# Scoring the first four units of attention in f32 from keys and queries projected into row strips

## The chip, the cores and the metric

One Trainium2 chip, 8 cores. Each core computes one element of the batch with the same program and its own data; the cores exchange nothing. The metric is the device time of one execution, in microseconds, of the slowest core.

## The reference, cut to what matters

```
# x (8, 256, 128), ctx (8, 256, 128), mask (8, 1, 256, 256); 16 heads of 8; all f32
n  = layernorm(x)
qh, kh, vh = split(n @ w_q.T + b_q), split(ctx @ w_k.T + b_k), split(ctx @ w_v.T + b_v)
attn = softmax(qh kh^T / sqrt(8) + mask)          # per head, 256 x 256
x  = x + merge(attn vh) @ w_o.T + b_o
n2 = layernorm(x)
s  = sigmoid(n2 @ router.T); sc = s + e_bias      # 16 experts in 4 groups of 4
# the best 2 groups by the sum of their two best experts, in them the best 4 experts;
# weights s / sum(s) * 2.5
x  = x + sum_e w_e * (silu(n2 gate_e^T) * (n2 up_e^T)) down_e^T + shared MLP(n2)
```

## The kernel before, in words

Every engine has one instruction stream whose order is written out by hand; semaphores tie them together. TensorE (PE) multiplies and transposes, VectorE (DVE), ScalarE (ACT) and GpSimd (POOL) do the rest, SyncE (SP) issues DMAs.

**Loads.** SP loads x, waits for it, and then issues the whole of `middle` (both token tiles of the mask, w_v, b_v, b_o, w_o, the router; 528 KB), the gate/up weights in two parts and the down weights. ACT issues `front` (b_q, b_k, the context transposed, w_k, w_q; 257 KB).

**Start.** PE runs matmuls on zeros (`keep_busy`, L361). `norm_x` on DVE computes the statistics of both token tiles (L834 to L845), waits for one `pow` of POOL for both (L298), and normalizes (L847, L851). PE projects the keys (L366), transposes the normalized x (L401), projects the queries (L407). Each projection is split into a high part (f32r, ACT: L681, L687) and the rest (f32r, DVE: L858, L864). `lay_keys` and `lay_queries` (L377, L378, L391, L394) multiply high and low by 0/1 matrices that place each head's 8 numbers in four copies on a strip of 32 partitions, so that one f32r matmul with 32 rows gives the product of the sums; the copies out of PSUM are `keep_keys` (ACT, L695) and `keep_queries` (the first DVE, L870, the others ACT, L701). Queries come in three parts: tile 0's groups 0 and 1, tile 0's groups 2 and 3, tile 1. `project_v` (L414) and `values` (L876) prepare v.

**Attention.** A unit is two heads of one token tile; there are 16, in 4 quads of 4 units (quads 0 and 1 are tile 0, quads 2 and 3 tile 1). `scores(q)` (L430) fills four PSUM banks for a quad and waits until all maxima of the quad before are taken. For each unit DVE adds the mask and takes the row maxima (`maxima`, L889, two instructions per unit); one of POOL, ACT, DVE subtracts the maxima (`shift`: L304, L708, L897; the string `SHIFT_ON` says which); PE transposes (`turn`, L446, into two banks in turn), ACT takes the exponential (`exps`, L718), PE multiplies with v (`weigh`, L461, two per quad). Then the output of a quad is copied (`keep_o`), turned (`turn_o`, L476), divided by the sums (`over_sums`, L910, L912). Between them ACT and POOL split the gate/up weights (`high_weights` L737, `low_weights` L322).

**End.** Output projection, second layernorm, routing (some 13 small DVE steps for a tile), ten stages of gate/up, silu, weighting, transposing, and the down projection.

PE's order from the first scores on is: scores(0), lay_keys(1), lay_queries(1), turn(0), lay_queries(2), turn(1), scores(1), turn(2), turn(3), weigh(0, 0), weigh(0, 1), turn(4), turn(5), scores(2), turn_o(0), turn(6), ... ACT's: shift(0), keep_keys(1), keep_queries(1), exps(0), keep_queries(2), exps(1), high_weights(0), exps(2), exps(3), shift(5), ... DVE's: maxima(0) to maxima(3), shift(3), values, half_bias, maxima(4) to maxima(7), shift(7), over_sums(0), maxima(8), ...

## Time and profile before

| what | us |
|---|---|
| median of the runs (2 runs: 49.76 and 50.07) | 49.92 |
| the profiled execution's own time | 50.24 |
| span of its slowest core (core 2), first to last instruction | 48.0 |
| spans of its eight cores | 46.4 to 48.0 |
| PE busy in the span | 41.1 (86%) |
| DVE busy | 34.0 (71%) |
| ACT busy | 30.7 (64%) |
| POOL busy | 23.9 (50%) |

The profile shows one core's execution, the slowest one's. The span lies inside the measured time; what is outside is 50.24 - 48.0 = 2.24 us here. The shares of busy time are averages over stages that differ much: in the first fifth DVE does little, between 11 and 29 us it is busy nearly without a gap.

### The profile page before, as it was taken

To read this page: it belongs to the slowest core of one execution; us is meant where nothing else is said; L and a number is where in the kernel's file an instruction comes from. 1 tells how busy PE (TensorE), PEld (TensorE's weight loads), DVE (VectorE), ACT (ScalarE), POOL (GpSimd) and SP (SyncE) were. 2 spreads that over 40 slices of the span, in tenths; PEclk is the share of its full clock that TensorE was granted. 3 is DMA by queue.
4 is the path that set the end of the run, shared out by engine and by line. 5 is a ranking of instruction groups with operands and counts; after the bars stand their busy time and mean duration, and the time that the engine had idled before them with its cause. 6 is when DMAs were issued, how large, how long until landed. Compare 5 with 4: busy or idle time off the path is not lost.

```text
span 48.0 us, 1157 instructions; the slowest of 8 cores (46.4 to 48.0 us)
## 1 busy us (share of the span) xinstructions
PE 41.1 (86%) x383; PEld 31.4 (65%) x383; DVE 34.0 (71%) x169; ACT 30.7 (64%) x75; POOL 23.9 (50%) x36
## 2 busy tenths in 40 slices
PE   2999999197799899979989799999969999979900
PEld 1334467176788577748847587878849789959800
DVE  1008645309999999999999996389996998985020
ACT  0896169006589999997996899933659376084100
POOL 3991500053992979888987998600148000470000
PEclk9999999999999999999999999999999999999999
DMA  0460279899920000000000000000000000001001
GB/s 0 73 229 26 32 246 259 215 287 375 391 119 0 20 0 0 0 0 0 0 14 0 0 0 0 0 7 0 0 0 0 0 0 14 0 0 49 6 0 55
DMA packets 1157, 2.90 MB, mean 60 GB/s; under 512 B 128, under 2 KB 512, under 8 KB 1152
## 3 DMA queue, kind: packets, MB, share of 16 engines
q1 hardware_dynamic: 1008, 2.57, 17.4%
q10 hardware_dynamic: 144, 0.26, 1.5%
q8 instruction: 3, 0.05, 0.4%
q14 instruction: 2, 0.02, 0.1%
HBM read 2.70 MB, written 0.13 MB: 59 GB/s over the span
## 4 chain that ended last, share of the span: by engine, by line
PE 37%; DMA 18%; ACT 16%; DVE 12%; POOL 6%; issue 5%; DVEq 0%; ACTq 0%
DMA mid_sb<-middle 12%; PE ps_t L446 8%; ACT prob L718 8%; DMA x_in<-x 6%; POOL sco L304 4%; PE ps_s L561 4%; PE ps_c L561 4%; PE ps_s L430 3%; DVE sco L889 2%; PE ps_o L546 2%; PE ps_s L526 2%; PE ps_t L546 2%; PE ps_s L522 2%; PE ps_s L523 2%; ACT gate_up_high L737 2%
## 5 line engine op out<-in xcount | busy, mean ns | idle before, releaser
L889 DVE CUSTOM_DVE_ANT_0 sco<-ps_s,mid_sb 128x256 f32<-128x256 f32 x32 | 11.4, 417 | 1.8 <-PE ps_s L430 1.8
L304 POOL TENSOR_TENSOR sco<-sco,mx 128x512 f32<-128x512 f32 (+1 forms) x9 | 8.9, 992 | 2.9 <-DVE mx L889 2.8
L446 PE MATMUL ps_t<-ident,sco 128*128 128x128 f32 x64 | 8.9, 277 | 1.2 <-ACT sco L708 0.7
L718 ACT ACTIVATE prob<-ps_t 128x512 f32<-128x512 f32 (+1 forms) x17 | 9.0, 571 | 1.2 <-PE ps_t L446 1.0
L446 PEld LDWEIGHTS ps_t<-ident,sco 128*128 128x128 f32 x64 | 7.0, 141 | 2.4 <-POOL sco L304 1.2
L322 POOL TENSOR_TENSOR gate_up_low<-gate_up_t,gate_up_high 128x512 fp32r<-128x512 f32 (+1 forms) x5 | 7.2, 1441 | 0.9 <-ACT gate_up_high L737 0.9
L361 PE MATMUL ps_s<-zeros 128*128 128x512 bf16 (+1 forms) x12 | 4.9, 563 | 0.9 <-POOL zeros L282 0.9
L461 PE MATMUL ps_o<-prob,v_ext 128*32 128x128 f32 x128 | 5.0, 278 | 0.3 <-ACT prob L718 0.3
L330 POOL TENSOR_TENSOR hid_w<-hid,e_w 128x256 f32<-128x256 f32 x4 | 2.6, 671 | 5.1 <-DVE hid L1019 5.1
L708 ACT ACTIVATE sco<-sco,mx 128x256 f32<-128x256 f32 x7 | 3.3, 509 | 2.8 <-DVE mx L889 2.8
L749 ACT ACTIVATE g_act<-ps_s,rstd 128x256 f32<-128x256 f32 (+1 forms) x8 | 3.5, 451 | 2.1 <-PE ps_s L526 2.1
L461 PEld LDWEIGHTS ps_o<-prob,v_ext 128*32 128x32 f32 x128 | 3.0, 109 | 1.6 <-ACT prob L718 0.9
L897 DVE TENSOR_TENSOR sco<-sco,mx 128x512 f32<-128x512 f32 x4 | 3.9, 971 | 0.1
L361 PEld LDWEIGHTS ps_s<-zeros 128*128 128x128 bf16 x12 | 1.6, 139 | 3.2 <-issue 2.2
L522 PE MATMUL ps_s<-gate_up_high,x_high 128*128 128x512 f32 (+1 forms) x9 | 3.6, 398 | 0.0
L526 PE MATMUL ps_s<-gate_up_high,x_low 128*128 128x512 f32 (+1 forms) x9 | 3.2, 356 | 0.0
L310 POOL TENSOR_TENSOR rstd<-var,neg_half 128x1 f32<-128x1 f32 x2 | 1.1, 552 | 4.1 <-DVE var L933 4.1
L523 PE MATMUL ps_s<-gate_up_low,x_high 128*128 128x512 f32 (+1 forms) x9 | 3.1, 341 | 0.0
L737 ACT CAST gate_up_high<-gate_up_t 128x512 fp32r<-128x512 f32 (+1 forms) x5 | 2.9, 576 | 0.0
L315 POOL TENSOR_TENSOR x_bias<-x_in,mid_sb 128x256 f32<-128x256 f32 x1 | 0.7, 724 | 4.1 <-DMA mid_sb<-middle 4.1
L889 DVE DVE_READ_ACCUMULATOR2_ANT mx<- 128x1 f32 x32 | 2.6, 81 | 0.0
L561 PEld LDWEIGHTS ps_c<-down_t,hid_t 128*128 128x128 f32 x18 | 2.4, 191 | 0.2
(163 smaller groups left out, 92.6 us busy)
## 6 DMA issues: line engine op xcount, KB each, us to landing
gate_up_t<-w_gate_up SPq DMA_DIRECT2D x1, 768.0 KB, 8.4
down_t<-w_down SPq DMA_DIRECT2D x1, 576.0 KB, 9.4
mid_sb<-middle SPq DMA_DIRECT2D x1, 528.0 KB, 5.7
gate_up_t<-w_gate_up SPq DMA_DIRECT2D x1, 384.0 KB, 6.7
front_sb<-front ACTq DMA_DIRECT2D x1, 257.0 KB, 3.3
x_in<-x SPq DMA_DIRECT2D x1, 128.0 KB, 3.0
out<-y_sb SPq DMA_DIRECT2D x2, 64.0 KB, 1.5
```

What stands on the lines that cost most here:

```text
L304: nc.gpsimd.tensor_tensor(sco[:, u, at], sco[:, u, at], mx[:, u, at].unsqueeze(2).to_broadcast([P, len(heads), S]), ALU.subtract).then_inc ...
L322: nc.gpsimd.tensor_tensor(gate_up_low[:, cols], gate_up_t[:, cols], gate_up_high[:, cols].bitcast(f32), ALU.subtract).then_inc(weights_low, 1)
L361: nc.tensor.matmul(bank[:, 0:cols], zeros[:].to_broadcast([P, P]), zeros[:].to_broadcast([P, cols]), start=True, stop=True)
L446: last = nc.tensor.transpose(ps_t[u % 2][:, at:at + P], sco[:, u, n, k * P:(k + 1) * P], ident[:])
L461: last = nc.tensor.matmul(ps_o[r * ROWS:(r + 1) * ROWS, n * P:(n + 1) * P], v_ext[:, k, g * PER_QUAD + r, :], prob[:, first + r // 2, r % ...
L522: nc.tensor.matmul(out, x2_high[:, t, :], gate_up_high[:, cols], start=True, stop=False)
L523: nc.tensor.matmul(out, x2_high[:, t, :], gate_up_low[:, cols], start=False, stop=False)
L526: last = nc.tensor.matmul(out, x2_low[:, t, :], gate_up_high[:, cols], start=False, stop=True)
L561: last = nc.tensor.matmul(ps_down[t][min(p, 1)], hid_t[:, t, c, :], down_t[:, c, :], start=(c < 2), stop=(c == 0 or c == NC - 1))
L718: last = nc.scalar.activation(prob[:, u, at].rearrange("p n k s -> p (n k s)"), ps_t[u % 2][:, at.start * S:at.stop * S], ACT.Exp, scale=sign)
L889: nc.vector.tensor_tensor_reduce(out=sco[:, u, m, :], in0=ps_s[r][:, n * S:(n + 1) * S], in1=mask_sb[:, t, :], scale=1.0, scalar=LOWEST, o ...
L897: nc.vector.tensor_tensor(sco[:, u, at], sco[:, u, at], mx[:, u, at].unsqueeze(2).to_broadcast([P, len(heads), S]), ALU.subtract).then_inc ...
```

## The change

The four units of the first quad (groups 0 and 1 of tile 0) no longer pass through the high and low parts and the packing. `first_keys(g)` projects the keys of four heads straight into four strips of 32 partitions (four matmuls of 32 output rows each, f32), ACT adds the bias; `first_queries` does so for the queries of both groups, DVE adds the bias; `first_scores` multiplies the first 8 rows of each strip, in f32. The packed keys and queries for the other quads are made afterwards, between the pieces of the first quad: PE's order, ACT's and DVE's are rewritten up to exps(3). `lay_keys(0)` is needed only by scores(2) now; `lay_queries` has two parts, tile 0's groups 2 and 3, and tile 1. The two `keep_busy` matmuls behind the key projection are gone.

Around it: `front` is issued by SP right behind x instead of by ACT, and has four more columns; `middle` is loaded in three parts (mask of tile 0; w_v, b_v, b_o; mask of tile 1 and the rest), each with its semaphore; the first layernorm goes tile by tile, with one `pow` for each, and subtracts and scales in one instruction; POOL's sum of x and b_o moves behind shift(2); some PSUM banks are assigned otherwise.

```diff
-QUERY_PARTS = [(0, range(0, 2)), (0, range(2, GROUPS)), (1, range(GROUPS))]
+QUERY_PARTS = [(0, range(2, GROUPS)), (1, range(GROUPS))]
...
+def heads_from(g, r):
+    h = g * PER_QUAD + r
+    return slice(h * HD, h * HD + ROWS)
...
-FRONT, FRONT_N = columns(b_q=1, b_k=1, ctx=S, w_k=D, w_q=D)
-MIDDLE, MIDDLE_N = columns(mask=TT * S, w_v=D, b_v=D, b_o=D, w_o=D, router=E, b_e=E)
+FRONT, FRONT_N = columns(b_q=1, b_k=1, b_q_rows=2, b_k_rows=2, ctx=S, w_k=D, w_q=D)
+MIDDLE, MIDDLE_N = columns(mask0=S, w_v=D, b_v=D, b_o=D, mask1=S, w_o=D, router=E, b_e=E)
+MIDDLE_PARTS = slice(0, MIDDLE["w_v"].start), slice(MIDDLE["w_v"].start, MIDDLE["mask1"].start), slice(MIDDLE["mask1"].start, MIDDLE_N)
...
+        bq_first, q_first, k_first = sb("bq_first", [P, 2]), sb("q_first", [P, 2, P]), sb("k_first", [P, 2, S])
...
-        ps_xn, ps_q = [ps_o[:, 0:P], ps_s[1][:, 0:P]], [ps_s[0][:, 0:P], ps_s[1][:, 0:P]]
-        ps_k, ps_v = ps_s[2][:, 0:S], ps_o[:, 0:TT * D]
-        ps_keys = ps_t
-        ps_queries = [ps_c[:, 0:2 * P], ps_c[:, 0:2 * P], ps_c[:]]
+        ps_xn, ps_q = [ps_s[1][:, 0:P], ps_s[2][:, 0:P]], [ps_t[0][:, 0:P], ps_c[:, 0:P]]
+        ps_k, ps_v = ps_o[:, 0:S], ps_o[:, 0:TT * D]
+        ps_q_first, ps_k_first = ps_c[:, 0:2 * P], [ps_t[n][:, 0:S] for n in range(2)]
+        ps_keys = [ps_o, ps_t[1]]
+        ps_queries = [ps_c[:, 0:2 * P], ps_c[:]]
...
             sp.dma_start(x_in[:].rearrange("p t d -> p (t d)"), x).then_inc(x_loaded, 16)
+            sp.dma_start(front_sb[:], front).then_inc(front_loaded, 16)
             sp.wait_ge(x_loaded, 16)
-            sp.dma_start(mid_sb[:], middle).then_inc(mid_loaded, 16)
+            for n, cols in enumerate(MIDDLE_PARTS):
+                sp.dma_start(mid_sb[:, cols], middle[:, cols]).then_inc(mid_loaded[n], 16)
...
+            def rsqrt1(t):
+                if t == 0:
+                    pool.wait_ge(pool_const, 2)
+                pool.wait_ge(ln1_step, TT + 2 * t + 2)
+                nc.gpsimd.tensor_tensor(rstd1[:, t:t + 1], var1[:, t:t + 1], neg_half[:], ALU.pow).then_inc(rstd1_ready, 1)
             nc.gpsimd.memset(v_ext[:], 0.0).then_inc(pool_const, 1)
             pool.wait_ge(pool_const, 3)
             nc.gpsimd.memset(v_ext[:, :, :, HD:HD + 1], 1.0).then_inc(v_zeroed, 1)
-            pool.wait_ge(ln1_step, 2 * TT + 1)
-            nc.gpsimd.tensor_tensor(rstd1[:], var1[:], neg_half[:], ALU.pow).then_inc(rstd1_ready, 1)
+            rsqrt1(0)
+            rsqrt1(1)
...
             shift(2)
+            add_bias()
             low_weights(0)
...
+            def first_keys(g):
+                if g == 0:
+                    pe.wait_ge(front_loaded, 16)
+                for r in range(PER_QUAD):
+                    last = nc.tensor.matmul(ps_k_first[g][r * ROWS:(r + 1) * ROWS, :], wk_t[:, heads_from(g, r)], ctx_t,
+                                            start=True, stop=True)
+                last.then_inc(k_first_done, 1)
+            def first_queries():
+                pe.wait_ge(wq_ready, 1)
+                pe.wait_ge(xn_t_ready, 1)
+                for g in range(2):
+                    for r in range(PER_QUAD):
+                        last = nc.tensor.matmul(ps_q_first[r * ROWS:(r + 1) * ROWS, g * P:(g + 1) * P], wq_scaled[:, heads_from(g, r)],
+                                                xn_t[:, 0:P], start=True, stop=True)
+                last.then_inc(q_first_done, 1)
+            def first_scores():
+                pe.wait_ge(k_first_ready, 2)
+                pe.wait_ge(q_first_ready, 1)
+                pe.wait_ge(xn_t_ready, 2)
+                for g in range(2):
+                    for r in range(PER_QUAD):
+                        rows = slice(r * ROWS, r * ROWS + HD)
+                        last = nc.tensor.matmul(ps_s[r][:, g * S:(g + 1) * S], q_first[rows, g, :], k_first[rows, g, :],
+                                                start=True, stop=True)
+                last.then_inc(scores_done, 1)
...
             def lay_keys(pair):
-                if pair == 0:
+                if pair == 1:
                     pe.wait_ge(lay_zeroed, 4)
                     pe.wait_ge(lay_ready, 4)
                     pe.wait_ge(k_high_ready, 1)
                     pe.wait_ge(k_low_ready, 1)
+                else:
+                    pe.wait_ge(v_ready, 1)
                 for n in range(2):
                     g = 2 * pair + n
                     nc.tensor.matmul(ps_keys[pair][:, n * S:(n + 1) * S], lay["k_high"][:, g, :], k_high[:], start=True, stop=False)
                     last = nc.tensor.matmul(ps_keys[pair][:, n * S:(n + 1) * S], lay["k_low"][:, g, :], k_low[:],
                                             start=False, stop=True)
-                last.then_inc(keys_laid, 1)
+                last.then_inc(keys_laid[pair], 1)
             def lay_queries(n):
                 t, groups = QUERY_PARTS[n]
                 pe.wait_ge(q_high_ready, t + 1)
-                if n > 0:
-                    pe.wait_ge(queries_ready[n - 1], 1)
+                if n == 0:
+                    pe.wait_ge(q_first_ready, 1)
+                pe.wait_ge(q_low_ready, t + 1)
                 for m, g in enumerate(groups):
                     at = ps_queries[n][:, m * P:(m + 1) * P]
                     nc.tensor.matmul(at, lay["q_high"][:, g, :], q_high[:, t * P:(t + 1) * P], start=True, stop=False)
-                    if m == 0:
-                        pe.wait_ge(q_low_ready, t + 1)
                     last = nc.tensor.matmul(at, lay["q_low"][:, g, :], q_low[:, t * P:(t + 1) * P], start=False, stop=True)
                 last.then_inc(queries_laid[n], 1)
@@ -402,14 +457,18 @@
             def project_q(t):
                 if t == 0:
-                    pe.wait_ge(wq_ready, 1)
-                pe.wait_ge(xn_t_ready, t + 1)
+                    pe.wait_ge(k_first_ready, 1)
+                else:
+                    pe.wait_ge(queries_ready[0], 1)
+                    pe.wait_ge(xn_t_ready, 2)
                 nc.tensor.matmul(ps_q[t], wq_scaled[:], xn_t[:, t * P:(t + 1) * P], start=True, stop=True).then_inc(q_done, 1)
             def project_v():
-                pe.wait_ge(mid_loaded, 16)
-                pe.wait_ge(xn_t_ready, 1)
+                pe.wait_ge(mid_loaded[1], 16)
+                pe.wait_ge(k_low_ready, 1)
                 for k in range(TT):
                     last = nc.tensor.matmul(ps_v[:, k * D:(k + 1) * D], ctx_t[:, k * P:(k + 1) * P], wv_t,
                                             start=True, stop=True)
@@ -418,12 +477,11 @@
             def scores(q):
                 t = q // 2
-                if q < 2:
-                    pe.wait_ge(keys_ready[q], 1)
-                pe.wait_ge(queries_ready[min(q, 2)], 1)
-                if q > 0:
-                    pe.wait_ge(maxed, maxed_quads(q))
+                if q < 3:
+                    pe.wait_ge(keys_ready[q % 2], 1)
+                pe.wait_ge(queries_ready[t], 1)
+                pe.wait_ge(maxed, maxed_quads(q))
...
-                if u < 2:
-                    pe.wait_ge(keys_ready[u], 1)
+                if u == 0:
+                    pe.wait_ge(q_low_ready, 1)
+                elif u == 1:
+                    pe.wait_ge(keys_ready[1], 1)
...
-                        pe.wait_ge(v_ready, 1)
+                        pe.wait_ge(keys_ready[0], 1)
...
             keep_busy(BRIDGE, ps_s[0], 256)
+            first_keys(0)
+            turn_xn(0)
+            first_keys(1)
+            first_queries()
+            turn_xn(1)
             project_k()
-            keep_busy(1, ps_s[0])
-            turn_xn(0)
-            turn_xn(1)
-            keep_busy(1, ps_s[0])
             project_q(0)
+            first_scores()
+            lay_keys(1)
+            turn(0)
+            lay_queries(0)
+            project_v()
+            turn(1)
+            lay_keys(0)
+            scores(1)
             project_q(1)
-            lay_keys(0)
-            lay_queries(0)
-            project_v()
-            scores(0)
-            lay_keys(1)
-            lay_queries(1)
-            turn(0)
-            lay_queries(2)
-            turn(1)
-            scores(1)
             turn(2)
             turn(3)
+            lay_queries(1)
             weigh(0, 0)
...
-            act.wait_ge(pool_const, 1)
-            act.dma_start(front_sb[:], front).then_inc(front_loaded, 16)
...
+            def first_keys(g):
+                act.wait_ge(k_first_done, g + 1)
+                nc.scalar.activation(k_first[:, g, :], ps_k_first[g], ACT.Identity, bias=b_k_rows[:, g:g + 1]).then_inc(k_first_ready, 1)
...
             nc.scalar.mul(wq_scaled[:], wq_t, scale).then_inc(wq_ready, 1)
+            first_keys(0)
+            first_keys(1)
+            keep_xn(1)
             high_of_k()
-            keep_xn(0)
-            keep_xn(1)
             high_of_q(0)
-            high_of_q(1)
-            keep_keys(0)
             shift(0)
             keep_keys(1)
-            keep_queries(1)
             exps(0)
-            keep_queries(2)
+            keep_queries(0)
+            keep_keys(0)
             exps(1)
+            high_of_q(1)
             high_weights(0)
             exps(2)
+            keep_queries(1)
             exps(3)
             shift(5)
...
+            def stats_x():
                 dve.wait_ge(x_loaded, 16)
                 for t in range(TT):
-                    stats_of(x_in, t, stats1, ln1_step)
+                    nc.vector.bn_stats(stats1[:, t, :], x_in[:, t, :]).then_inc(ln1_step, 1)
                 for t in range(TT):
                     dve.wait_ge(ln1_step, t + 1)
                     nc.vector.bn_aggr(mv1[:, t, :], stats1[:, t, :]).then_inc(ln1_step, 1)
-                dve.wait_ge(ln1_step, 2 * TT)
-                nc.vector.tensor_scalar(var1[:], mv1[:, :, 1], EPS, None, ALU.add).then_inc(ln1_step, 1)
-                for t in range(TT):
-                    nc.vector.tensor_scalar(xc[:, t, :], x_in[:, t, :], mv1[:, t, 0:1], None, ALU.subtract).then_inc(xc_ready, 1)
-                dve.wait_ge(rstd1_ready, 1)
-                for t in range(TT):
-                    dve.wait_ge(xc_ready, t + 1)
-                    nc.vector.tensor_scalar(xn[:, t, :], xc[:, t, :], rstd1[:, t:t + 1], None, ALU.mult).then_inc(xn_ready, 1)
+                    dve.wait_ge(ln1_step, TT + 2 * t + 1)
+                    nc.vector.tensor_scalar(var1[:, t:t + 1], mv1[:, t, 1:2], EPS, None, ALU.add).then_inc(ln1_step, 1)
+            def norm_x(t):
+                dve.wait_ge(rstd1_ready, t + 1)
+                nc.vector.tensor_scalar(xn[:, t, :], x_in[:, t, :], mv1[:, t, 0:1], rstd1[:, t:t + 1], ALU.subtract, ALU.mult)\
+                    .then_inc(xn_ready, 1)
+            def scale_bias():
                 dve.wait_ge(front_loaded, 16)
+                nc.vector.tensor_scalar(bq_first[:], b_q_rows, scale, None, ALU.mult).then_inc(bq_first_ready, 1)
...
+            def keep_xn(t):
+                dve.wait_ge(xn_turned, t + 1)
+                nc.vector.tensor_copy(xn_t[:, t * P:(t + 1) * P], ps_xn[t]).then_inc(xn_t_ready, 1)
+            def first_queries():
+                dve.wait_ge(q_first_done, 1)
+                dve.wait_ge(bq_first_ready, 1)
+                nc.vector.tensor_tensor(q_first[:], ps_q_first.rearrange("p (g s) -> p g s", g=2),
+                                        bq_first[:].unsqueeze(2).to_broadcast([P, 2, P]), ALU.add).then_inc(q_first_ready, 1)
...
-            norm_x()
+            stats_x()
+            norm_x(0)
+            norm_x(1)
+            scale_bias()
+            keep_xn(0)
+            first_queries()
+            maxima(0)
             low_of_k()
             low_of_q(0)
-            low_of_q(1)
-            keep_queries(0)
-            maxima(0)
             maxima(1)
+            values()
             maxima(2)
             maxima(3)
             shift(3)
-            values()
+            low_of_q(1)
             half_bias()
```

## Rows read from the trace of the kernel before

**Rows 1.** Spans and granted clock by core, the slowest and the fastest.
```profile
core 2: 48.0 us, clock 1.000
core 3: 46.4 us, clock 1.000
```

**Rows 2.** Timeline of core 3: start us, us, engine, line, operation [idle before].
```profile
2.93 0.49 DVE L834 BATCH_NORM_STATS2 stats<-x_in 128x6 f32<-128x128 f32 x2 [1.96 <-DMA x_in<-x]
...
4.55 0.59 PE L366 MATMUL ps_s<-front_sb 128*128 128x256 f32 x2
...
9.09 0.42 DVE L889 CUSTOM_DVE_ANT_0 sco<-ps_s,mid_sb 128x256 f32<-128x256 f32 x1 [0.81 <-PE ps_s L430]
```

**Rows 3.** Chain of core 2 that ended last: start us, us, what.
```profile
0.74 2.95 DMA x_in<-x
3.71 5.72 DMA mid_sb<-middle
9.47 0.71 PE ps_o L414 x4
```

**Rows 4.** Groups of the page: busy us, mean ns | idle before.
```profile
L718 ACT ACTIVATE prob<-ps_t 128x512 f32<-128x512 f32 (+1 forms) x17 | 9.0, 571 | 1.2 <-PE ps_t L446 1.0
...
L310 POOL TENSOR_TENSOR rstd<-var,neg_half 128x1 f32<-128x1 f32 x2 | 1.1, 552 | 4.1 <-DVE var L933 4.1
```

**Rows 5.** Timeline of core 2, 4.7 to 10.8 us.
```profile
4.71 1.06 PE L366 MATMUL ps_s<-front_sb 128*128 128x256 f32 x2
...
5.45 0.48 DVE L851 TENSOR_SCALAR xn<-xc,rstd 128x128 f32<-128x128 f32 x2 [0.45 <-POOL rstd L298]
...
6.31 0.48 DVE L858 SCALAR_TENSOR_TENSOR k_low<-ps_s,front_sb,k_high 128x256 fp32r<-128x256 f32 x1 [0.31 <-ACT k_high L681]
...
6.64 0.68 PE L407 MATMUL ps_s<-xn_t,wq_scaled 128*128 128x128 f32 x4
...
7.08 0.36 PE L377 MATMUL ps_t<-k_high,lay_k_high 128*128 128x256 f32 x1
7.13 0.62 ACT L687 ACTIVATE q_high<-ps_s,bq_scaled 128x128 fp32r<-128x128 f32 x2 [0.47 <-PE ps_s L407]
...
7.53 0.61 DVE L864 SCALAR_TENSOR_TENSOR q_low<-ps_s,bq_scaled,q_high 128x128 fp32r<-128x128 f32 x2 [0.74 <-ACT q_high L687]
...
7.63 0.25 PE L391 MATMUL ps_c<-q_high,lay_q_high 128*128 128x128 f32 x1
...
10.12 0.51 PE L430 MATMUL ps_s<-k_pack,q_pack 32*128 32x256 f32 x8
...
10.79 0.42 DVE L889 CUSTOM_DVE_ANT_0 sco<-ps_s,mid_sb 128x256 f32<-128x256 f32 x1 [1.83 <-PE ps_s L430]
```

**Rows 6.** Timeline of core 2, 12.7 to 19.6 us.
```profile
12.74 0.30 PE L391 MATMUL ps_c<-q_high,lay_q_high 128*128 128x128 f32 x1
...
13.67 1.25 DVE L897 TENSOR_TENSOR sco<-sco,mx 128x512 f32<-128x512 f32 x1
13.87 0.58 ACT L701 CAST q_pack<-ps_c 128x512 fp32r<-128x512 f32 x1 [0.19 <-PE ps_c L394]
...
14.84 0.41 DVE L876 TENSOR_TENSOR v_ext<-ps_o,mid_sb 128x256 f32<-128x256 f32 x1
...
15.25 0.41 DVE L889 CUSTOM_DVE_ANT_0 sco<-ps_s,mid_sb 128x256 f32<-128x256 f32 x1
...
16.49 0.64 PE L461 MATMUL ps_o<-prob,v_ext 128*32 128x128 f32 x16 [0.16 <-ACT prob L718]
...
17.19 1.09 PE L446 MATMUL ps_t<-ident,sco 128*128 128x128 f32 x8
...
18.11 0.94 DVE L897 TENSOR_TENSOR sco<-sco,mx 128x512 f32<-128x512 f32 x1
...
18.23 0.51 PE L430 MATMUL ps_s<-k_pack,q_pack 32*128 32x256 f32 x8
...
19.52 0.41 DVE L889 CUSTOM_DVE_ANT_0 sco<-ps_s,mid_sb 128x256 f32<-128x256 f32 x1
```

More of the change, by code:

```diff
@@ L309, in rsqrt2, with add_bias @@
                 pool.wait_ge(ln2_step[t], 3)
-                nc.gpsimd.tensor_tensor(rstd2[:, t:t + 1], var2[:, t:t + 1], neg_half[:, t:t + 1], ALU.pow)\
+                nc.gpsimd.tensor_tensor(rstd2[:, t:t + 1], var2[:, t:t + 1], neg_half[:], ALU.pow)\
                     .then_inc(rstd2_ready, 1)
-            pool.wait_ge(mid_loaded, 16)
-            nc.gpsimd.tensor_tensor(x_bias[:], x_in[:], b_o.unsqueeze(1).to_broadcast([P, TT, D]), ALU.add)\
-                .then_inc(x_bias_ready, 1)
+            def add_bias():
+                pool.wait_ge(mid_loaded[1], 16)
+                nc.gpsimd.tensor_tensor(x_bias[:], x_in[:], b_o.unsqueeze(1).to_broadcast([P, TT, D]), ALU.add)\
+                    .then_inc(x_bias_ready, 1)
             def low_weights(p):
@@ L484, in project_o @@
             def project_o(t):
+                if t == 0:
+                    pe.wait_ge(mid_loaded[2], 16)
                 pe.wait_ge(o_t_ready, t + 1)
@@ L1161, in on_all, with rows_of @@
     return np.broadcast_to(v[None, :], (P, v.shape[0]))
+def rows_of(v):
+    return np.stack([np.concatenate([v[heads_from(g, r)] for r in range(PER_QUAD)]) for g in range(2)], 1)
 def tokens(v):
```

44 lines of the change are left out of this document (19 added, 25 removed).

## The prediction

> **What bounds the kernel now.** I read the spans of the cores first, then where each core takes its first maxima, then the chain of waits, then the timeline around the first two quads. The cores differ by 1.6 us, 46.4 to 48.0 [rows 1]. Core 2 begins its first maxima at 10.79 [rows 5], core 3 at 9.09 [rows 2]; what follows takes 48.0 - 10.79 = 37.2 us and 46.4 - 9.09 = 37.3. So the cores differ in the front alone, and the change touches two stretches: the front up to the first maxima (call that moment T), and the part from T to where the new order ends. Core 2 has x at 3.69 and waits for `middle` until 9.43 [rows 3]; T comes 7.1 us after x there, and 6.2 us after x on core 3 (9.09 - 2.92, rows 2), whose PE never waited for `middle`. The late `middle` is thus worth 0.9 us on the slowest core, the rest of the front is computing.
>
> From T on DVE has no gap: four units and shift(3), then values at 14.84, maxima(4) at 15.25, maxima(8) at 19.52 [rows 6]. One turn of that loop, maxima(4) to maxima(8), is 19.52 - 15.25 = 4.27 us: the maxima until scores(2) can start at 18.23 are 2.98 of it, and the scores, turn_o and over_sums the other 1.29. PE comes back from turn(4) and turn(5) (17.19 to 18.23) just when the maxima are done. Nothing later in attention has slack to win back what a quad loses. T to maxima(4) is 4.46, T to maxima(8) 8.73, maxima(8) to the end 48.0 - 19.52 = 28.5.
>
> **The new front.** PE is on its zeros until 4.71 on core 2 [rows 5], whatever has landed, so first_keys(0) starts there as the key projection did. It moves as many columns through each of four strips as that projection did through the array: between 0.59 us (core 3, rows 2) and 1.06 (core 2, rows 5). These are TensorE's two levels, 2.4 and 1.2 GHz, at a granted clock shown as 1.000 in both [rows 1]; I take about 0.9, to 5.6. Meanwhile x is normalized by tile: `pow` for one column takes 0.55 [rows 4], and the first tile is ready at about 5.4 instead of 5.45 plus half of 0.48 = 5.7 [rows 5]. turn_xn(0) runs 5.6 to 5.9. The copy is on DVE now, behind norm_x(1) and two bias instructions, and is a PSUM read of half of values' 0.41 [rows 6], 0.3 with its start: 6.3. first_keys(1) fills PE until about 6.2 and costs nothing; without this cover it would be 0.6. first_queries is 16 passes of 128 columns on four strips, as one `weigh` is, 0.64 [rows 6]: 6.45 to 7.1. DVE's bias is a 128x256 read as values, 0.41: 7.5. Behind it PE has turn_xn(1) (0.13, an eighth of 1.04 in rows 6), the full key projection (0.43, two thirds of its 0.59) and a query projection (0.22), to 7.7. That covers the wait for DVE and is itself the bound by 0.1. first_scores has 16 passes of 256 columns, twice the columns of a `weigh`; without its 0.2 of draining that is 2 x 0.43 = 0.85. Scores to maxima takes 10.79 - 10.12 = 0.67 now, 0.45 of it beyond the 0.21 of streaming, so 0.85 + 0.4 = 1.3: T = 9.0. No row shows f32 in row strips; `weigh` shows f32 in column strips, and the scores show row strips in f32r, so I take four at a time. One at a time per matmul would add 0.85.
>
> The mask: its first part has the 128 KB of x, which took 2.95 from issue to landing [rows 3]; issued at 3.7 it is there by 6.7, and even at the 9.43 of the whole `middle` it would cost 0.4. The part with w_v is wanted at T + 2.8 only. `front` goes out 0.1 us later on the same queue; below 4.7 that is covered by the zeros, beyond it costs what it is late. If x lands earlier (core 3 had it at 2.9, rows 2), T falls by 0.3 at most, since PE's 4.71 stands. T lies between 8.4 (high level from 4.7 on, x early) and 9.7 (low level in first_keys(1) and first_queries, 0.7 more), against 10.79.
>
> In the array, the new front changes from strips to the full array or back five times. In the rows the scores start in strips at 10.12 [rows 5] while project_v, from 9.47 for 0.71 us, still runs to 10.18 [rows 3]: no stop is seen. 
>
> **From T to maxima(8), in time after T.** DVE now takes low_of_k after unit 0. Two maxima and a start are 0.8 (a quad of eight takes 13.67 - 10.79 = 2.88, rows 5 and 6), so low_of_k (0.48, rows 5) runs 0.8 to 1.3, low_of_q(0) (0.31, half of 0.61) to 1.5, maxima(1) to 2.3. Then stands `values`, waiting for v. PE makes v behind lay_keys(1), which itself waits for low_of_k: lay_keys(1) 1.35, 0.55 long (7.63 - 7.08, rows 5); turn(0) 0.5 (half of 1.04); lay_queries(0) 0.45; project_v 0.7 [rows 3]: v at 3.5. DVE stands still for 1.2 us, with maxima(2), maxima(3) and shift(3) queued behind, and for these scores(1) waits. values to 3.85, maxima to 5.3, scores(1) 5.45. project_q(1) stands behind scores(1): 5.9, ACT's high part 0.45 later (7.13 - 6.64, rows 5) at 6.3, DVE's low part 0.35 on, 6.7 to 7.0. shift(3) has covered DVE from 5.35 to 6.4 (0.94 to 1.25, rows 6); 0.3 is a second wait. maxima(4) at 7.05, against 4.46: 2.6 later, of which 1.0 is added DVE work (low_of_k 0.4 and the low parts of q 0.3 each) and 1.5 waiting.
>
> PE takes lay_queries(1) at 7.15, eight matmuls that took from 12.74 to the copy at 13.87 [rows 6]: copy at 8.3 to 8.85 (0.58). On ACT exps(3) is queued behind this copy: to 9.35 (mean 0.57, rows 4). weigh(0, 1) waits for it, and turn(4), turn(5) and scores(2) are queued behind. weigh to scores(2) took 18.23 - 16.49 = 1.74, with 0.15 of waiting for POOL in it; 1.6 gives scores(2) at 10.95, while the maxima are done by 9.9. From scores(2) to maxima(8) 1.29: 12.2, against 8.73. So 3.5 us are added: 1.0 of work, 2.5 of waiting. Taking every handover short gives 11.6, with some 0.1 more at each of four handovers 12.6. Added work on ACT (first_keys twice, two smaller copies) lies before T or in its waits; POOL's x_bias (moved behind shift(2)) ends near T + 6.5, before low_weights(0) could start at 7.1. The later parts of SP's loads go 0.7 us later; the first high_weights comes at T + 6.6, near 15.6, against 14.8 before, so that is covered.
>
> **Sum.** 9.0 + 12.2 + 28.5 = 49.7 us of span, 1.7 more than core 2 has. The part outside the span is 50.24 - 48.0 = 2.24: 51.9. The profiled execution is 0.3 above the median of 49.92: **51.6 us**. Bounds of this case: T and the stretch up to maxima(8) seldom err to the same side, so 50.8 to 52.5.
>
> **Rivals.**
> *The waits stay small.* v comes before DVE wants it and exps(3) isn't held, so that only DVE's added work counts: 9.0 + 8.73 + 1.0 + 28.5 = 47.2, time 49.1; with T = 8.5 48.6. For it speaks that DVE's list is full and that T does gain 1.8; against it that every link up to v is PE's own order behind low_of_k. This is the case on the other side, and it decides where project_v ends before T + 2.3. 0.14, half of it below 48.9.
> *The second hold doesn't bite.* maxima(8) follows maxima(4) by the old 4.27: T + 11.3, span 48.8, time 50.7, 50.0 to 50.8 as T varies. It needs exps(3) 0.9 us earlier. 0.20.
> *TensorE stays at 1.2 GHz through the first quad.* The zeros behind the key projection are gone, and the strips wait for DVE and ACT. Then first_keys(1), first_queries, both projections and first_scores each take their columns twice: 0.43 + 0.43 + 0.43 + 0.22 + 0.85 = 2.4, less what a wait covers, 2.0; time 53.6. Against it: core 3 is at 2.4 GHz by 4.55 and core 2 soon after 5.8 after the same zeros. The Trainium skill, page TensorE: Matmul & The Clock Gate, section HAM oscillation — how this bites in real kernels, says that TensorE falls back to its cold clock when it waits too long between groups of matmuls; by that the case would come true. 0.08, with serial strips (52.5) 0.05 more.
> *The front doesn't get earlier*, because the small steps or the changes of tiling cost what the wait for `middle` cost: T = 10.0, time 52.6. 0.06.
>
> **How the numbers follow.** The forecast has 0.47, the second hold 0.20, the waits small 0.14, the three dear cases 0.19. A range of 49.4 to 52.9 holds the first two, the third's nearest edge, and the dear cases except the slow clock: 0.8. A change below 2% (48.9 to 50.9) can hardly be told from none. Faster than 48.9: 0.08. Slower than 50.9: nearly all of the forecast (0.44) and the dear ones, 0.63. Between: 0.29.
>
> **What would show it.** T near 9.0 on the slowest core. DVE idle before values for about 1.2 us, released by PE's project_v; idle before low_of_q(1), released by ACT. ACT idle before the copy of the last queries, exps(3) behind it; maxima(4) at T + 7, maxima(8) at T + 12.2, and 28.5 us from there to the end as before. The forecast is wrong if PE reaches project_v sooner, if T is far from 9, or if the loop after maxima(8) is shorter than 4.3.

## The result and the profile after

The changed kernel takes 53.95 us (median of 11 runs, 53.17 to 55.83) against 49.88 (10 runs of the kernel before, 49.75 to 53.56). The ratio is 1.076 [1.071, 1.081]: 7.6% slower, where 3.4% was forecast (51.6 us), and above the range of 49.4 to 52.9. The ratios leave out executions in which one die ran longer at a lower clock and those more than 1.5% above the fastest of their kernel, six of these eleven, so that what a single late core costs shows in the medians and not in the ratios. The profiled execution took 53.74 us, with 1.84 outside its span.

Spans and mean granted clock by core, after:

```profile
core 0: 50.9 us, clock 0.966
core 1: 51.9 us, clock 0.967
core 2: 51.3 us, clock 0.967
...
core 7: 50.8 us, clock 0.966
```

Before, the cores show 1.000 [rows 1]. Three of the 40 slices (1.3 us each) in the page's second part, PEclk, say where it is lost, and windows of core 1 say when (start and end, length, then the busy share of PE, PEld, DVE, ACT and POOL with counts, then PEclk, DMA share, GB/s):

```profile
PEclk9999999975599999999999999999999999999999
```

```profile
10.00:11.00 1.00, 0.31 (x2) 0.34 (x3) 1.00 (x5) 0.34 (x1) 0.61 (x1) 0.95 0.87 292
11.00:12.00 1.00, 1.00 (x7) 1.00 (x6) 0.48 (x4) 0.27 (x1) 0.44 (x1) 0.50 0.93 310
...
14.00:15.00 1.00, 1.00 (x8) 0.78 (x7) 0.71 (x4) 0.00 (x0) 0.00 (x0) 0.84 0.00 0
```

From 10.9 to 14.3 us TensorE is at 1.2 GHz, a granted clock of 0.50, and it is busy all that time. The timeline of core 1 around it (start us, us, engine, line, operation, idle before and its releaser):

```profile
5.18 0.64 PE L393 MATMUL ps_t<-front_sb 128*32 128x256 f32 x8 [0.61 <-DMA front_sb<-front]
...
6.56 0.64 PE L402 MATMUL ps_c<-xn_t,wq_scaled 128*32 128x128 f32 x16
...
8.04 1.15 PE L415 MATMUL ps_s<-k_first,q_first 8*128 8x256 f32 x16
...
9.37 0.42 DVE L955 CUSTOM_DVE_ANT_0 sco<-ps_s,mid_sb 128x256 f32<-128x256 f32 x1 [1.68 <-PE ps_s L415]
...
10.69 0.36 PE L434 MATMUL ps_t<-k_high,lay_k_high 128*128 128x256 f32 x1 [1.50 <-DVE k_low L919]
...
13.09 1.16 PE L473 MATMUL ps_o<-mid_sb,front_sb 128*128 128x128 f32 x4
...
14.29 0.42 DVE L942 TENSOR_TENSOR v_ext<-ps_o,mid_sb 128x256 f32<-128x256 f32 x1 [2.81 <-PE ps_o L473]
...
17.60 0.35 DVE L925 SCALAR_TENSOR_TENSOR q_low<-ps_c,bq_scaled,q_high 128x128 fp32r<-128x128 f32 x1 [0.54 <-ACT q_high L749]
...
17.94 0.41 DVE L955 CUSTOM_DVE_ANT_0 sco<-ps_s,mid_sb 128x256 f32<-128x256 f32 x1
...
19.21 0.59 ACT L763 CAST q_pack<-ps_c 128x512 fp32r<-128x512 f32 x1 [0.86 <-PE ps_c L449]
...
21.95 0.51 PE L488 MATMUL ps_s<-k_pack,q_pack 32*128 32x256 f32 x8
...
23.25 0.41 DVE L955 CUSTOM_DVE_ANT_0 sco<-ps_s,mid_sb 128x256 f32<-128x256 f32 x1
```

Read against the prediction: T is 9.37, 1.4 earlier than on the slowest core before [rows 5]. Then both forecast stops (stretches in which an engine waits) stand where they were put: DVE idle ahead of `values`, released by project_v, and ahead of low_of_q(1), released by ACT; ACT idle ahead of the last queries' copy; scores(2) at 21.95, though maxima(7) is over by 20.8. But the first stop is 2.8 us, not 1.2, because the four steps of PE between them (lay_keys(1), turn(0), lay_queries(0), project_v) took 10.69 to 14.25.

The same three marks on all cores, in us (read from each core's timeline as above; "first" to "maxima(8)" is the stretch of the prediction):

| | T | T to maxima(4) | T to maxima(8) | maxima(8) to end |
|---|---|---|---|---|
| before | 9.09 to 10.79 | 4.46 | 8.73 | 28.5 |
| forecast | 9.0 (slowest) | 7.05 | 12.2 | 28.5 |
| after, core 1 | 9.37 | 8.57 | 13.88 | 28.65 |
| after, all cores | 8.67 to 9.79 | 7.61 to 8.57 | 12.91 to 13.88 | 28.6 to 28.8 |

So the excess lies in the stretch, 0.7 to 1.7 us above the forecast by core, and in T, up to 0.8. This asks three questions: what the clock costs, why T is late, and what the order costs with the clock held.

### The profile page after: what moved, and what is told of

It is laid out like the page before. It is cut to its first block, busy times and chain, and to the rows that moved or that the text cites. A ratio compares the mean times of both kernels' runs of the same rounds, so it can differ in the third digit from the quotient of the medians.

```text
span 51.9 us, 1234 instructions; the slowest of 8 cores (50.8 to 51.9 us)
## 1 busy us (share of the span) xinstructions
PE 43.4 (84%) x417; PEld 33.3 (64%) x417; DVE 34.0 (66%) x170; ACT 31.6 (61%) x76; POOL 24.3 (47%) x37
## 3 DMA queue, kind: packets, MB, share of 16 engines
q1 hardware_dynamic: 1440, 2.84, 20.8%
## 4 chain that ended last, share of the span: by engine, by line
PE 50%; DVE 16%; ACT 13%; DMA 8%; issue 5%; POOL 2%; SPq 1%; DVEq 0%; ACTq 0%
PE ps_t L507 9%; DMA front_sb<-front 8%; ACT prob L780 7%; DVE sco L955 5%; PE ps_s L624 3%; PE ps_c L624 3%; PE ps_s L488 3%; PE ps_o L522 2%; PE ps_t L393 2%; PE ps_s L415 2%; POOL sco L326 2%; PE ps_o L609 2%; PE ps_o L473 2%; PE ps_s L589 2%; PE ps_c L448 2%
## 5 line engine op out<-in xcount | busy, mean ns | idle before, releaser
L507 PE MATMUL ps_t<-ident,sco 128*128 128x128 f32 x64 | 9.4, 287 | 0.5 <-ACT prob L780 0.3
L507 PEld LDWEIGHTS ps_t<-ident,sco 128*128 128x128 f32 x64 | 7.7, 149 | 1.3 <-POOL sco L326 0.9
L385 PE MATMUL ps_s<-zeros 128*128 128x512 bf16 (+1 forms) x10 | 3.7, 546 | 0.9 <-POOL zeros L298 0.9
L624 PE MATMUL ps_s<-down_t,hid_t 128*128 128x128 f32 x18 | 2.5, 275 | 0.0
```

The source lines that it names most:

```text
L385: nc.tensor.matmul(bank[:, 0:cols], zeros[:].to_broadcast([P, P]), zeros[:].to_broadcast([P, cols]), start=True, stop=True)
L507: last = nc.tensor.transpose(ps_t[u % 2][:, at:at + P], sco[:, u, n, k * P:(k + 1) * P], ident[:])
L624: last = nc.tensor.matmul(ps_down[t][min(p, 1)], hid_t[:, t, c, :], down_t[:, c, :], start=(c < 2), stop=(c == 0 or c == NC - 1))
```

## The experiments

Twelve kernels. T (the start of the first maxima) and the stretch (T to maxima(8)) are from each one's profile; every ratio is to runs of the kernel before on the same chip. "The fill" is five matmuls on zeros. A late core is one whose T comes at least 1 us behind that of nearly all the others or, where only spans are on record, whose span is 1 us longer at a clock no lower than theirs.

**1. Clock held: `e1_fill`.** Matmuls on zeros in PE's gap behind first_scores.

```
             first_scores()
+            keep_busy(5, ps_t[1])
             lay_keys(1)
```

> The changed kernel with five matmuls on zeros (512 columns each) between the first scores and the laying of the keys, where PE stood idle 1.5 us for DVE's low part of the keys. Theory A (PE's standing still lets its clock drop to 1.2 GHz from 10.7 to 14.6 us, and the doubled matmuls lie on the path to the values): the granted clock stays at 1.00, the stretch from the first maxima to maxima(8) falls from 13.9 to about 12.3 us, and the time by 1.4 to 1.7 us. Rival B (the clock drops for something that came before the idle stretch, or the slow matmuls are off the path): clock still near 0.967 or the stretch within 0.3 of 13.9, and the time within 0.3 us of the changed kernel.

The stretch was 12.36 (12.35 to 12.37) on all eight cores. The windows of core 4 where core 1 of after shows 0.50:

```profile
11.00:12.00 1.00, 1.00 (x11) 1.00 (x11) 0.55 (x4) 0.49 (x2) 0.37 (x1) 1.00 0.86 341
```

```profile
12.14 0.66 PE L473 MATMUL ps_o<-mid_sb,front_sb 128*128 128x128 f32 x4
...
12.84 0.42 DVE L943 TENSOR_TENSOR v_ext<-ps_o,mid_sb 128x256 f32<-128x256 f32 x1 [1.29 <-PE ps_o L473]
```

project_v takes 0.66 instead of 1.16, and DVE's stop is 1.29, as forecast (1.2). The clock thus costs 0.6 to 1.5 us of the stretch, 1.52 on core 1. The time was still 54.42 (52.95 to 55.23, 4 runs, beside 50.15), and in the profiled run, 55.23, cores 6 and 7 had T at 12.35 and 11.66. Core 6:

```profile
6.70 0.64 PE L393 MATMUL ps_t<-front_sb 128*32 128x256 f32 x8 [1.93 <-DMA front_sb<-front]
```

```profile
9.00:10.00 1.00, 1.00 (x7) 0.82 (x4) 0.42 (x1) 0.27 (x1) 0.00 (x0) 0.50 0.87 240
```

`front`, issued at 1.16, landed at 6.7 there. After that wait of 1.93 us the clock fell here too, ahead of T, from 7.9 to 11.3 us. From first_keys(0) to T it is 5.65 us, where core 1 of the changed kernel has 4.19. On core 7 `front` landed at 5.39, hardly later than the 5.18 of that core 1, but its first matmuls ran at 1.2 GHz:

```profile
5.39 1.08 PE L393 MATMUL ps_t<-front_sb 128*32 128x256 f32 x8 [0.47 <-DMA front_sb<-front]
...
8.94 1.06 PE L420 MATMUL ps_o<-front_sb 128*128 128x256 f32 x2
```

They took 1.08 and 1.06 instead of 0.64 and 0.60, and T came 6.27 us after first_keys(0). So a late `front` is a second fault of the change, and the low level in the front adds 1.5 to 2.1 us to it on a late core.

**2. v first: `e2_v_first`.** project_v() moved to directly behind first_scores().

```
             first_scores()
+            project_v()
             lay_keys(1)
             turn(0)
             lay_queries(0)
-            project_v()
```

> The changed kernel with the projection of v moved ahead of the laying of the second quad's keys on PE; nothing else. Theory A (DVE's 2.8 us standstill before the values, caused by PE's order, is on the path): the values start some 2.5 us earlier, scores(1) about 1.3 us earlier, as far as PE's list behind it allows, and the time falls by 0.8 to 1.5 us. Rival C (PE's own list up to scores(1) is the bound, so that v's place only moves the waiting): scores(1) and maxima(4) within 0.3 us of where they were, time within 0.3 us.

54.0 us, ratio 1.061 [1.050, 1.072]. `values` began at T + 2.04 to 2.26 instead of T + 3.7 to 4.9, and on the two cores that kept their clock the stretch was 11.48. The six others fell to 1.2 GHz between 11.0 and 13.5 us, with a stretch of 12.7 to 12.9, and one of them had T at 11.89. Having v ahead of lay_keys(1), turn(0) and lay_queries(0) is worth 0.9 us at a held clock (11.48 against 12.36); PE's wait of 1.5 us for low_of_k stayed, now in front of project_v.

**3. low parts first: `e3_low_first`.** On DVE low_of_k() and low_of_q(0) before maxima(0), so that lay_keys(1) need not wait.

```
-            maxima(0)
             low_of_k()
             low_of_q(0)
+            maxima(0)
```

> The changed kernel with DVE's low parts of the keys and of tile 0's queries moved ahead of maxima(0), into the 1.7 us in which DVE waited for the first scores; nothing else. Theory A (the order 'maxima(0), low_of_k' is what makes PE stand still and the clock drop): first maxima as before or 0.1 later, PE goes on at once, clock near 1.00, first maxima to maxima(8) 13.9 down to about 11.9, time down by about 2.0 us. Rival B (the clock drops anyhow): only the 0.7 us of DVE work goes out of the stretch, time down by 0.4 to 0.7 us.

55.26 us (54.19 to 57.5, no ratio); in the profiled run, 54.19, core 4 had T at 11.58. The clock was expected to hold, and it fell on three cores (stretch 12.7); on the five that kept it the stretch was 12.08. PE's stop had only moved: it ran lay_keys(1) at once and then waited for shift(0). Core 0:

```profile
9.88 0.28 PE L435 MATMUL ps_t<-k_low,lay_k_low 128*128 128x256 f32 x1
11.24 0.63 PE L507 MATMUL ps_t<-ident,sco 128*128 128x128 f32 x4 [1.08 <-ACT sco L770]
```

A wait that is removed with too little work behind it comes back one step later.

**4. The loads alone: `e4_loads`.** The kernel before with `middle` in three parts (the lines are those of experiment 11) and `front` issued by SP behind x.

```
             sp.dma_start(x_in...)
+            sp.dma_start(front_sb[:], front).then_inc(front_loaded, 16)
...
-            act.dma_start(front_sb[:], front).then_inc(front_loaded, 16)
```

> The kernel before with only the loads of the change: front issued by SP behind x, middle in three parts, each wait on its part. Theory A (the wait for middle costs the slowest core up to 0.9 us, and the parts take it away): spans of the cores down to 46.3 to 47.1, time down by 0.6 to 0.9 us against before. Rival D (front lands later behind x, or the wait for w_v stays, since parts share the same engines): time within 0.3 us of before. Rival E: front 0.5 us or more later on the slowest core, which delays the key projection: slower than before by 0.3 to 0.8.

50.91 us (49.83 to 51.26, 4 runs, beside 50.15; no ratio): no gain. In three of the four executions one core alone spans 49.0 to 49.5 us and the others 48.0 at most, all at a clock of 0.996 or more. `front` landed 2.5 to 4.6 us after its issue at 1.16, where the kernel before had 2.6 to 3.8 after an issue at 1.00.

**5. Clock held and `front` back on ACT: `f1_fill_act_front`.** Experiment 1 with `front` issued as in the kernel before.

```
             # SP
-            sp.dma_start(front_sb[:], front).then_inc(front_loaded, 16)
             # ACT, its first instructions
+            act.wait_ge(pool_const, 1)
+            act.dma_start(front_sb[:], front).then_inc(front_loaded, 16)
```

> The changed kernel with the five matmuls on zeros of the run e1_fill, and front issued by ACT again, beside x. Theory F (front comes late because it stands behind x on SP's queue and the parts of middle, issued as soon as x is there, run beside its tail): front lands at 3.6 to 4.8 us on all cores as in the kernel before, x later (2.9 to 3.7), the first maxima are at 8.3 to 9.4 on every core without a straggler, first maxima to maxima(8) stays 12.4, time 51.6 to 52.2. Rival G (front lands late on some core whoever issues it): stragglers stay, first maxima above 10 on some core, time 52.9 or more.

52.55 us (52.44 to 52.64), ratio 1.056 [1.049, 1.064]. T was 9.14 to 9.63, the stretch 12.35 to 12.37 on every core, `front` landed 2.7 to 3.2 after its issue, and none of four runs had a late core. This is the forecast's own stretch (12.2), and a time 0.95 above the forecast's 51.6, most of it in T: on the two cores with T at 9.62 and 9.63 first_keys(0) took 1.08.

**6. `middle` kept back: `f2_fill_middle_late`.** Experiment 1 with SP waiting for `front` before it issues `middle`, to see whether `middle` is what delays `front`.

```
+            sp.wait_ge(front_loaded, 16)
             for n, cols in enumerate(MIDDLE_PARTS):
```

> The changed kernel with the filling matmuls, and SP issuing middle only when front too has landed. Theory F1 (the middle parts beside it delay front): front lands by 4.5 on every core, first maxima at most 9.3, time about 52.0; the first mask part lands some 3.3 us later, at 7.8 at most, in time. Theory F2 (standing behind x on one queue delays it, middle has no part): front is as late and as scattered as in e1_fill (3.7 to 6.7), middle later still, time as e1_fill's or up to 0.5 us more.

52.75 us (52.68 to 54.52), 1.060 [1.051, 1.069]. `front` still took up to 4.4 us on some cores (2.7 to 4.4), with nothing behind it. What the late ones share, against experiment 5, is the queue behind x. The longest (5.5 in experiment 1) is not in this profile, but in another of the four executions two cores span 52.6 and 52.7 us and the rest 50.9 at most, so late cores come without `middle` beside `front` too.

**7. Another order: `f3_order`.** `front` on ACT, no fill; the pieces reordered so that each wait has work in it.

```
PE:  first_scores, project_v, lay_keys(1), lay_queries(0), turn(0), project_q(1),
     turn(1), lay_keys(0), scores(1), turn(2), lay_queries(1), turn(3), weigh(0, 0)
ACT: shift(0), keep_keys(1), keep_queries(0), exps(0), high_of_q(1), keep_keys(0),
     exps(1), high_weights(0), exps(2), keep_queries(1), exps(3)
DVE: low_of_k, low_of_q(0), maxima(0), maxima(1), values, maxima(2), maxima(3),
     low_of_q(1), shift(3), half_bias
```

> The changed kernel with front on ACT, and another order around the first quad, the same instructions: low parts of keys and tile 0's queries ahead of maxima(0); project_v ahead of lay_keys(1); lay_queries(0) ahead of turn(0); project_q(1), its high and low part and lay_queries(1) earlier. No filling matmuls. If the 2.5 us of waiting that the prediction found (values, low_of_q(1), exps(3) behind the last queries' copy) are matters of order alone, first maxima to maxima(8) falls from 12.4 (at a high clock) to 9.2 to 9.8 us, first maxima at about 9.2, time 48.9 to 49.8, at or a little below the kernel before. Rival H (the added work itself, not its order, fills PE and ACT in that stretch): first maxima to maxima(8) 11 or more, time 50.8 or more. If the clock drops all the same, 0.6 to 1.5 us more in either case.

49.96 us (49.81 to 50.07), ratio 1.004 [0.997, 1.011]: 3.6 us below experiment 10, which has the order as given. The stretch was 9.69 to 9.72, the clock 1.000 on seven cores and 0.995 on the eighth. DVE now goes without a stop from the first maxima into `values` (core 5):

```profile
9.63 0.42 DVE L956 CUSTOM_DVE_ANT_0 sco<-ps_s,mid_sb 128x256 f32<-128x256 f32 x1 [0.19 <-PE ps_s L414]
...
11.01 0.42 DVE L943 TENSOR_TENSOR v_ext<-ps_o,mid_sb 128x256 f32<-128x256 f32 x1
...
14.32 0.41 DVE L956 CUSTOM_DVE_ANT_0 sco<-ps_s,mid_sb 128x256 f32<-128x256 f32 x1
...
18.04 0.51 PE L487 MATMUL ps_s<-k_pack,q_pack 32*128 32x256 f32 x8
```

The second hold (scores(2) kept back though the maxima are done) is still there: maxima(7) is over at 17.1, scores(2) comes at 18.04.

**8. Half of that order: `f4_fill_q1_early`.** Experiment 1 with project_q(1), high_of_q(1), low_of_q(1) and lay_queries(1) earlier, project_v left where the change has it.

```
PE:  project_v, project_q(1), turn(1), lay_keys(0), scores(1), turn(2), lay_queries(1), turn(3)
ACT: high_of_q(1), keep_keys(0)
DVE: maxima(3), low_of_q(1), shift(3)
```

> The changed kernel with the filling matmuls and only tile 1's queries earlier: project_q(1) behind project_v, its high part ahead of keep_keys(0), its low part ahead of shift(3), lay_queries(1) ahead of turn(3). If the chain scores(1), project_q(1), high, low, lay_queries(1), copy, exps(3) is what holds scores(2), first maxima to maxima(8) falls from 12.36 by 1.0 to 1.5 us, to about 11.1; the wait before values stays. Rival: exps(3) is held by something else, the stretch stays within 0.3 of 12.36. Against e1_fill the time moves by the same amount; front is on SP's queue as there, so the slowest core may be a straggler.

52.72 us (51.58 to 53.77), 1.039 [1.027, 1.052]; stretch 11.35 to 11.37. The early second tile's queries are worth 1.0 us: 0.34 before maxima(4) (6.71 instead of 7.05) and 0.66 behind it.

**9. More of it: `g1_order2`.** Experiment 7 with the second tile's queries earlier still.

```
PE:   first_scores, project_v, project_q(1), lay_keys(1), lay_queries(0), turn(0),
      lay_queries(1), turn(1), lay_keys(0), scores(1), turn(2), turn(3)
ACT:  shift(0), high_of_q(1), keep_keys(1), keep_queries(0), exps(0), keep_queries(1),
      exps(1), keep_keys(0), exps(2), high_weights(0)
DVE:  low_of_q(1) before values; POOL: add_bias behind shift(6)
```

> f3_order with four more moves: project_q(1) right behind project_v in the bank of tile 0's queries, lay_queries(1) ahead of turn(1), its copy behind exps(0), exps(1) ahead of keep_keys(0), and POOL's x_bias behind shift(6). In f3_order scores(2) started 0.9 us after the maxima were done, behind PE's list. If that list is the bound and lay_queries(1) now fills PE's pauses before turn(1), first maxima to maxima(8) falls from 9.70 to about 9.2, and the time from 49.96 to about 49.5, a ratio to the kernel before of 0.985 to 1.0. Rival: the moved steps delay scores(1), maxima(4) comes 0.3 to 0.5 later and the time stays at 49.9 to 50.3.

A miss: 50.76 us (50.38 to 50.85), 1.018 [1.012, 1.023], stretch 10.4. T to maxima(4) stayed at 4.8 and maxima(4) to maxima(8) grew from 5.0 to 5.6. The edit has more moves than the four that the expectation names (high_of_q(1), low_of_q(1) and exps(2) too, and turn(0) now waits for both low parts of q); which of them did it was not separated.

**10. Only `front` back on ACT: `g2_act_front`.** The edit of experiment 5 to the change, without the fill.

> The changed kernel with front issued by ACT, nothing else. Theory F (front behind x on one queue makes the slowest core late) says first maxima at 9.0 to 9.7 on every core and no stragglers; theory A (the clock) says that it still falls to 0.967 on most cores, first maxima to maxima(8) 12.9 to 13.9. Together a time of 53.0 to 53.6, 0.5 to 1.0 above f1_fill_act_front's 52.55 and up to 0.9 below the changed kernel's. If the time is at f1_fill_act_front's, the clock cost nothing on the slowest core.

53.58 us (52.73 to 53.91), 1.078 [1.069, 1.086]. Experiment 5 differs by the fill alone, which is worth 1.0 us of the time (53.58 to 52.55, ratios 1.078 and 1.056). Beside the changed kernel (1.076) the queue alone wins nothing that the ratios show, but no core spans more than 52.0 us in any of four executions, where the changed kernel has cores of up to 54.0. The cores of the profile show what no mean shows (a low and a high one, both with the same 1.50 us of PE waiting for low_of_k):

```profile
core 3: 50.7 us, clock 0.966
...
core 6: 50.8 us, clock 1.000
```

Core 6:

```profile
4.84 1.08 PE L392 MATMUL ps_t<-front_sb 128*32 128x256 f32 x8
...
9.73 0.42 DVE L956 CUSTOM_DVE_ANT_0 sco<-ps_s,mid_sb 128x256 f32<-128x256 f32 x1 [1.67 <-PE ps_s L414]
...
11.05 0.35 PE L433 MATMUL ps_t<-k_high,lay_k_high 128*128 128x256 f32 x1 [1.50 <-DVE k_low L920]
```

Core 3:

```profile
4.61 0.64 PE L392 MATMUL ps_t<-front_sb 128*32 128x256 f32 x8
...
8.80 0.42 DVE L956 CUSTOM_DVE_ANT_0 sco<-ps_s,mid_sb 128x256 f32<-128x256 f32 x1 [1.69 <-PE ps_s L414]
...
10.12 0.36 PE L433 MATMUL ps_t<-k_high,lay_k_high 128*128 128x256 f32 x1 [1.50 <-DVE k_low L920]
```

Core 6 ran first_keys(0) at 1.2 GHz, had T at 9.73 and then kept 2.4 GHz: stretch 12.35. Core 3 was at 2.4 GHz early, had T at 8.80 and lost the clock at 11 us: stretch 13.18. All four cores with T at 9.6 or later kept the clock, all four with T at 9.1 or earlier lost it, and all eight end at 50.6 to 50.8. So an earlier T was paid back to the clock in this execution, and the fall comes behind the wait, but the wait does not decide it alone.

**11. Only `middle` in three parts: `g3_split_only`.** The kernel before, else untouched.

```
-            sp.dma_start(mid_sb[:], middle).then_inc(mid_loaded, 16)
+            for n, cols in enumerate(MIDDLE_PARTS):
+                sp.dma_start(mid_sb[:, cols], middle[:, cols]).then_inc(mid_loaded[n], 16)
```

> The kernel before with middle in three parts, front on ACT as before. The prediction put the wait for middle at 0.9 us on the slowest core. If that is so and the parts take it away, every core's first maxima come 6.2 to 7.1 us after x, 10.3 at the latest, and the time falls by 0.3 to 0.7 us (ratio 0.985 to 0.995); the cores whose key projection ran at 1.2 GHz are then the slowest. If e4_loads' lack of a gain came from the parts and not from the queue, the time is at or above the kernel before here too.

49.27 us (49.17 to 49.47), ratio 0.990 [0.983, 0.996]: the only kernel of the study whose interval lies below 1. T is 8.91 to 10.11, against 10.79 on the slowest core before, so of the 0.9 us that the prediction gave to the late `middle` 0.7 came; the stretch is 8.73 as before. Core 7, its slowest, goes into project_v right behind the queries' laying (8.56), with no wait for a load; it is late since its key projection ran at 1.2 GHz (1.22 us from 4.94):

```profile
8.67 0.66 PE L417 MATMUL ps_o<-mid_sb,front_sb 128*128 128x128 f32 x4
```

**12. And the norm by tile: `h1_split_norm`.** Experiment 11 with the change's first layernorm.

```
-                nc.vector.tensor_scalar(xn[:, t, :], xc[:, t, :], rstd1[:, t:t + 1], None, ALU.mult)...
+                dve.wait_ge(rstd1_ready, t + 1)
+                nc.vector.tensor_scalar(xn[:, t, :], x_in[:, t, :], mv1[:, t, 0:1], rstd1[:, t:t + 1], ALU.subtract, ALU.mult)...
```

> g3_split_only with the first layernorm by tile, as in the change: one pow for each tile, subtract and scale in one instruction. The prediction had the first tile of the normalized x 0.3 us earlier and let PE's key projection be the bound. On the slowest cores of g3_split_only the key projection ran at 1.2 GHz to 6.2 us, when x was long normalized, so the slowest core and the time stay within 0.2 us of g3_split_only's 49.27 and the ratio to the kernel before is 0.985 to 0.995. Rival: x's norm bounds the slowest core after all, time down to 49.0, ratio 0.983 or less.

49.80 us (49.60 to 50.06, 12 runs, beside 49.97), ratio 0.999 [0.995, 1.002]: the gain of experiment 11 is gone. T is 8.86 to 10.0, hardly earlier, and the stretch is 9.13 on every core, 0.4 longer, all of it between maxima(4) and maxima(8). DVE, core 7:

```profile
17.45 0.22 DVE L916 TENSOR_TENSOR o_sb<-ps_c,den 128x64 f32<-128x64 f32 x1
17.99 0.42 DVE L893 CUSTOM_DVE_ANT_0 sco<-ps_s,mid_sb 128x256 f32<-128x256 f32 x1 [0.31 <-issue]
```

The scores were there (PE had begun them at 16.30), and "issue" means that the trace shows nothing that DVE waited for. This place is far from the edit; its cause stays open.

## Why the prediction was wrong, by its own steps

**The order's waits: placed right.** Both stops and both queues behind them stand where they were placed. With the clock held the stretch is 12.36 (forecast 12.2), maxima(4) at T + 7.05 (7.05). Of the 3.63 added, 2.65 went when only the order (and `front`'s queue) was changed (stretch 9.71 in experiment 7) and 1.0 stayed, where the prediction has 2.5 of waiting and 1.0 of work. In the 1.0 that stayed there is still a hold of scores(2) by 0.9, and low_of_k has moved ahead of T, so that its agreement with the 1.0 of work is partly chance.

**The clock: the step that failed.** The sum has every step behind T at 2.4 GHz, and the rival "TensorE stays at 1.2 GHz through the first quad" got 0.08. It was priced only up to first_scores, as a clock that does not rise. What came was a clock that rose and fell again behind T: project_v 1.16 instead of 0.66 to 0.71, turn(0) and the two laying steps alike. It adds 1.52 on core 1, and 0.55 to 1.3 elsewhere. That this rival's price, 53.6, lies near the measured 53.95 is chance: its 2.0 us were to fall ahead of T, and they fell behind it. The prediction saw PE wait from T to T + 1.35, and wrote down what that does to DVE, but not what it may do to PE's own clock. The Trainium skill, page TensorE: Matmul & The Clock Gate, section HAM oscillation — how this bites in real kernels, says that TensorE starts cold again after a long wait between groups of matmuls. The trace agrees in so far as the fall follows the wait of 1.50 us. It differs in that the matmuls begin again at 2.4 GHz and the clock falls 0.2 us (core 1) to 1.6 us (core 2) later, and in that four cores of experiment 10 have the same wait and no fall.

Before, core 2's PE waits too and keeps its clock:

```profile
9.47 0.71 PE L414 MATMUL ps_o<-mid_sb,front_sb 128*128 128x128 f32 x4 [0.98 <-DMA mid_sb<-middle]
```

Its wait is 0.98 us and the new one 1.50, but length alone does not part them: in experiment 3 a wait of 1.08 us was followed by the fall on three cores and not on five. What is shown is that work in the wait keeps the clock: behind the fill it held through the stretch on all 32 cores profiled (experiments 1, 5, 6 and 8), and with real work there on all 16 of experiments 7 and 9. What else decides stays open.

**T: a term too small by 0.4 to 0.8.** "`front` goes out 0.1 us later on the same queue; below 4.7 that is covered by the zeros" fails: it landed at 5.16 on core 1. From there to T it is 9.37 - 5.18 = 4.19, where the prediction has 9.0 - 4.71 = 4.29. With `front` early again (experiments 5 and 10) the slowest core still has 9.6 to 9.7: on these cores first_keys(0) takes 1.08 and not the 0.9 between the two levels, and the two full projections and turn_xn(1) stand between first_queries and first_scores for 0.9 (7.49 to 8.40 on core 6), not 0.6. The case for four f32 strips at a time holds: first_keys 0.64, first_queries 0.64, first_scores 1.15 for 16 passes of 256 columns (forecast 0.85 plus start). One at a time is excluded. The changes between strips and full array cost little: on core 1 first_keys(0), the transpose and first_keys(1) start at 5.18, 5.75 and 6.01, so 0.57 and 0.26 us apart, where the forecast has 0.43 and 0.13 for the columns alone; at most 0.14 is left for a change. The Trainium skill, page TensorEngine Tiling (Array Packing), section Key Properties, has such a change drain TensorE; these starts leave no room for the 0.2 us each that the prediction tried, though a shorter stop is not excluded.

**The end: right**, 28.65 against 28.5. **Sum for core 1:** T 0.37 more, the stretch 1.68 more, the end 0.15 more: 51.9 of span instead of 49.7. Less 0.4 outside the span, 53.74 instead of 51.9.

**The rivals.** Small waits (0.14) and no second hold (0.20) are out by experiment 1. That the front does not get earlier (0.06) is half true: against the old slowest T of 10.79 it gains 1.0 to 1.4, but `middle` in parts alone brings 10.11, so that strips and f32 add 0.5 (9.63 in experiment 7). Those 0.5 are bought with the 1.0 that the stretch keeps at best. This is why even the good order ends at 1.004.

## What to carry to other kernels

When an edit takes cover work from behind a stage, price each new wait of TensorE twice: for those who wait for it, and for the matmuls behind it at half the clock; then look for real work to lie in the gap, as an order that had it cost 3.6 us less than one that had not. Test the cheap part of a change alone: here a transfer in three parts gave 1% and the large rest gave it away. And where a start needs two loads, try them on two queues: here the second load behind x on one queue made single cores late.
